# First attention of a two-layer transformer on 8 cores: places made as pairs of 32-row products, zero products at the first looks, fills ahead of the last looks, and the next stage's big loads issued seven steps later

**Profiler page.** The page is one execution under the profiler, slowest core; times in us unless marked ns, Lnnn a source line. Parts: engine busy times, 40 slices in busy tenths (PEclk is TensorE's granted clock), DMA queues, the critical chain, the costliest instruction groups (busy, mean ns, idle before and its releaser), DMA issues. The chain is left out here.

```text
span 868.5 us, 16234 instructions; the slowest of 8 cores (855.6 to 868.5 us)
## 1 busy us (share of the span) xinstructions
PE 778.8 (90%) x4800; PEld 378.2 (44%) x4819; DVE 471.5 (54%) x797; ACT 460.0 (53%) x998; POOL 165.3 (19%) x233
## 2 busy tenths in 40 slices
PE   5989999999996988888998998978799998997998
PEld 2544323232232444456555655743222222244898
DVE  3168787877840055565465455238978885015121
ACT  4346777878784713444446245332368787841221
POOL 5240201202143113221050330120100101105100
PEclk9899999999998999999999999999989999997999
DMA  7787500101036238000000000069200634008000
GB/s 144 135 157 125 81 2 2 26 2 28 1 65 152 37 110 224 1 1 1 1 2 2 1 1 2 1 105 163 28 1 1 112 147 159 15 1 218 2 2 13
DMA packets 55024, 49.19 MB, mean 57 GB/s; under 512 B 22313, under 2 KB 46014, under 8 KB 54942
## 3 DMA queue, kind: packets, MB, share of 16 engines
q1 hardware_dynamic: 54942, 48.16, 26.3%
HBM read 40.48 MB, written 6.05 MB: 54 GB/s over the span
## 5 line engine op out<-in xcount | busy, mean ns | idle before, releaser
L906 DVE TENSOR_REDUCE first_mx<-first_ps 128x2 f32<-128x1024 f32 (+4 forms) x136 | 144.2, 1097 | 40.9 <-PE first_ps L985 23.1
L877 ACT ACTIVATE first_prob<-first_ps 128x512 f32<-128x512 f32 (+4 forms) x272 | 135.4, 565 | 32.8 <-PE first_ps L1013 22.6
L906 DVE TENSOR_REDUCE last_mx<-last_ps 128x2 f32<-128x1024 f32 (+1 forms) x104 | 117.1, 1179 | 21.7 <-PE last_ps L985 21.2
L877 ACT ACTIVATE last_prob<-last_ps 128x512 f32<-128x512 f32 (+1 forms) x208 | 111.5, 598 | 26.4 <-PE last_ps L1013 25.6
L1013 PE MATMUL first_ps<-first_cross_qpack,first_cross_kpack 112*128 112x512 bf16 (+1 forms) x208 | 64.8, 391 | 9.0 <-ACT first_prob L877 7.8
L1013 PE MATMUL last_ps<-last_late_qpack,last_late_kpack 112*128 112x512 bf16 (+1 forms) x208 | 66.9, 394 | 3.5 <-ACT last_prob L877 2.2
L1028 PE MATMUL last_ps<-last_prob,all_late_vals 128*17 128x512 f32 (+3 forms) x536 | 59.3, 515 | 0.9 <-ACT last_work L861 0.9
L1028 PE MATMUL first_ps<-first_prob,first_cross_vals 128*17 128x512 f32 (+2 forms) x424 | 55.1, 590 | 0.3
L1013 PEld LDWEIGHTS first_ps<-first_cross_qpack,first_cross_kpack 112*128 112x128 bf16 (+1 forms) x208 | 18.0, 99 | 70.9 <-issue 66.2
L1013 PEld LDWEIGHTS last_ps<-last_late_qpack,last_late_kpack 112*128 112x128 bf16 (+1 forms) x208 | 16.9, 99 | 71.5 <-issue 69.7
L1973 PE MATMUL local_ps<-local_hnT,local_w 128*128 128x256 f32 (+1 forms) x192 | 44.6, 382 | 1.7 <-DVE local_hnT L1805 1.1
(11 more groups left out here) (337 smaller groups left out, 1283.6 us busy)
## 6 DMA issues: line engine op xcount, KB each, us to landing
tail_w<-in_L_ffn_W SPq DMA_DIRECT2D x8, 1024.0 KB, 9.6
first_cross_kpack<-cross_kspill SPq DMA_DIRECT2D x24, 200.1 KB, 5.9
last_late_kpack<-late_kspill SPq DMA_DIRECT2D x24, 200.1 KB, 7.8
moe_w<-in_L_ffn_W SPq DMA_DIRECT2D x8, 512.0 KB, 8.5
local_w<-in_L_ffn_w SPq DMA_DIRECT2D x2, 1364.0 KB
late_kspill<-first_beside_parts SPq DMA_DIRECT2D x6, 300.8 KB, 8.3
first_work<-first_den_spill SPq DMA_DIRECT2D x28, 64.0 KB, 2.1
first_cross_qpack<-cross_qspill SPq DMA_DIRECT2D x24, 64.0 KB, 3.6
```

Of the source, the lines that this page charges most:

```text
L877: nc.scalar.activation(prob[0:rows, i % PROBS, q0:T], ps[0:rows, SCORE_BANK + i % S2_RING, q0:T], ACT.Exp, scale=SCALE).then_inc(exp_done, 1)
L906: nc.vector.tensor_reduce(out, src, AX_X, ALU.max).then_inc(jobs.taken["dve"], 1)
```

**Old kernel.**

| stretch of core 4 (us) | length | PE busy | DVE busy | ACT busy | granted clock | DMA share |
|---|---|---|---|---|---|---|
| 48.6 to 63.6, looks with key and value fills | 15.0 | 14.35 | 11.79 | 7.16 | 0.89 | 0.88 |
| 63.6 to 87.6, looks with places | 24.0 | 24.00 | 20.20 | 15.49 | 1.00 | 0.78 |
| 87.6 to 95.7, group 0's maxima, last looks and places | 8.1 | 7.40 | 4.52 | 6.25 | 1.00 | 1.08 |
| 230 to 253, steps of self groups 2 and 3 | 23.0 | 20.93 | 15.87 | 15.83 | 1.00 | 0.07 |
| 253 to 285, steps with the late keys | 32.0 | 22.89 | 4.21 | 19.56 | 0.89 | 0.72 |
| 285 to 300, steps with late values | 15.0 | 15.00 | 0.49 | 13.38 | 1.00 | 0.24 |

**Computes.**

```python
# layer 0, attention: B=4, T=512, C=256, TC=1601 context rows of 128, H=16 heads of D=16
q = _heads(x @ Wq + bq); k = _heads(x @ Wk + bk); v = _heads(x @ Wv + bv)
att = einsum('bhqd,bhkd->bhqk', q, k) * scale
att = where(causal, att, -inf)
y = einsum('bhqk,bhkd->bhqd', softmax(att), v)
qc = _heads(x @ Wcq + bcq)
kc = _heads(cross_input @ Wck + bck); vc = _heads(cross_input @ Wcv + bcv)
attc = einsum('bhqd,bhkd->bhqk', qc, kc) * scale
y = y + einsum('bhqk,bhkd->bhqd', softmax(attc), vc)
x = x + y @ Wp + bp
# then: local attention with a gated FFN (2 layers), a second cross attention on the
# same context, and a top-2 mixture of 8 experts
```

**Patch.** Four things are changed, all in the first attention. (1) A place job makes two heads, hh and hh + 2, in two banks: for each of the three parts, two products that read only 32 rows each (those of the pair that the head lies in), where one product read all 128 rows; ScalarE copies both banks in one instruction. The 32 jobs become 16, the products stay 96. (2) Each look of group 0 (and of nothing else) has one zero product of 512 columns ahead of it, two for the first query tile. (3) In the opening the fills follow every second look and end with the 22nd, so that the last four looks of group 0, the maxima and the four extra looks have none beside them; the wait for the last fills moves from the first score to the end of the opening. (4) The handed-on loads stand seven steps later in SyncE's order (step 62 where it was 55); what they wait for is the same. The second attention's flow (`in_pairs` false) stays as it was, but for the place of that wait.

```diff
--- before.py
+++ after.py
@@ -53,12 +53,12 @@
 OWN_BANKS = [0, 1, 2, 3]
 DEN_BANK, SPREAD_BANKS = 5, [4, 6, 7, 5]
 LAG = 2
-LAST_LOOK = 53
+LAST_LOOK, HAND_ON = 53, 7
 PROBS = 11
 LEAD_SCORES = 3
 WEIGH_HALF = T // 2
 SPLIT_RING, PREP_RING = 4, 7
-SUMS, FILL_BANKS = 2, [4, 5, 6]
+SUMS, FILL_BANKS, PAIR_BANKS = 2, [4, 5, 6], [4, 6]
 WARM_UP, TILL_NEXT = 12, 14
 TAIL_HALF = T // 2
 KEY_CHUNK = 401
@@ -643,6 +643,7 @@
 
     at_step = {s: [] for s in range(-1, STEPS + 4)}
     unit_of, units, fills = {}, [], []
+    in_pairs = not groups[0][0].placed
     for b, more in enumerate(beside):
         it, w = more["attention"], more["weights"]
         if more["steps"] is None:
@@ -668,7 +669,8 @@
         split = Splitter(nc, ph, ph, max(u[3] for u in units), "beside")
         split.units = units
     for it in attentions:
-        fills += [(("place", it, c, kind, hh), "act") for c in range(CT) for hh in range(H // CT) for kind in "qk" if kind in it.placed]
+        heads = (0, 1, 4, 5) if in_pairs else range(H // CT)
+        fills += [(("place", it, c, kind, hh), "act") for c in range(CT) for hh in heads for kind in "qk" if kind in it.placed]
     for n in range(NGR):
         at_step[first_step[n] - 1].append((("mx", n), "act"))
 
@@ -683,11 +685,14 @@
     order = [job for s in range(-1, STEPS) for job in through_ring(s)]
     assert [j for j in order if j[0][0] == "mx"] == [(("mx", n), "act") for n in range(NGR)]
     jobs = Jobs(ph, order, RING_BANKS, ps, f"{name}_ring")
-    fill = Jobs(ph, fills, FILL_BANKS, ps, f"{name}_fill")
+    fill = Jobs(ph, fills, PAIR_BANKS if in_pairs else FILL_BANKS, ps, f"{name}_fill")
     lead = fills[0:HG] if groups[0][0].placed else []
     opening, more_fills = list(lead), fills[len(lead):]
+    spots, each = ((through[0] - 4) // 2, 2) if in_pairs else (len(through_ring(-1)), 1)
     for i, entry in enumerate(through_ring(-1)):
-        opening += [entry] + more_fills[len(more_fills) * i // len(through_ring(-1)):len(more_fills) * (i + 1) // len(through_ring(-1))]
+        opening.append(entry)
+        if i % each == each - 1 and i // each < spots:
+            opening += more_fills[len(more_fills) * (i // each) // spots:len(more_fills) * (i // each + 1) // spots]
 
     odd_copied = ph.sem("odd_copied")
 
@@ -760,8 +765,8 @@
                             pack(sp, beside[b]["attention"], "k", c, rows)
                 if s == NT:
                     setup["loads"](sp)
-                if "handed_on" in setup and s == first_step[1 + max(n for n in range(NGR) if groups[n][0] is setup["handed_on"][0])]:
-                    sp.wait_ge(s2_mm, HG * s)
+                if "handed_on" in setup and s == HAND_ON + first_step[1 + max(n for n in range(NGR) if groups[n][0] is setup["handed_on"][0])]:
+                    sp.wait_ge(s2_mm, HG * (s - HAND_ON))
                     for dst, src, done in setup["handed_on"][1]:
                         sp.dma_start(dst, src).then_inc(done, 16)
                 if s > NT and s % 3 == 0 and setup["prefetch"]:
@@ -849,8 +854,9 @@
                 elif job[0] == "place":
                     _, it, c, kind, hh = job
                     dst, bias = (it.qpack, 0.0) if kind == "q" else (it.kpack, store["ones_at"][0:ROWS, hh % 2:hh % 2 + 1])
-                    nc.scalar.activation(dst[0:ROWS, 8 * c + hh, 0:T], bank[0:ROWS, 0:T], ACT.Copy if kind == "q" else ACT.Identity,
-                                         bias=bias).then_inc(mine.taken["act"], 1)
+                    to, src = (dst[0:ROWS, 8 * c + hh, 0:T], bank[0:ROWS, 0:T]) if not in_pairs else \
+                        (dst[0:ROWS, 8 * c + hh:8 * c + hh + 3:2, 0:T], fill.two_banks(job)[0:ROWS, :, 0:T])
+                    nc.scalar.activation(to, src, ACT.Copy if kind == "q" else ACT.Identity, bias=bias).then_inc(mine.taken["act"], 1)
                 else:
                     copy_largest(lambda out, src: nc.scalar.activation(out, src, ACT.Copy), job[1], 0).then_inc(jobs.taken["act"], 1)
 
@@ -978,7 +984,12 @@
                     elif kind in it.placed and not it.causal and (qt, ch) == (0, 0):
                         for h in (g * HG + first, g * HG + first + 1):
                             pe.wait_ge(*fill.taken_at(("place", it, h // 8, kind, h % 8)))
+                    elif kind in it.placed and (qt, ch) == (0, 0):
+                        for h in (g * HG + first, g * HG + first + 1):
+                            pe.wait_ge(*fill.taken_at(("place", it, h // 8, kind, h % 8 - (h % 4 & 2))))
                 ring_free(pe, job)
+                if n == 0 and in_pairs:
+                    keep_warm(nc, jobs.two_banks(job)[:, 0, :], k, 2 if qt == 0 else 1)
                 for t, to in tiles:
                     for odd in range(2):
                         h, rows = g * HG + first + odd, slice(64 * odd, 64 * odd + LEADING * D)
@@ -1004,9 +1015,6 @@
                     pe.wait_ge(*jobs.taken_at(("mx", n)))
                 if kt == 0 and m == 1:
                     pe.wait_ge(odd_copied, n + 1)
-                if i == 0:
-                    for job, _ in fills[-len(FILL_BANKS):]:
-                        pe.wait_ge(*fill.taken_at(job))
                 if i >= S2_RING:
                     pe.wait_ge(exp_done, i - S2_RING + 1)
                 out = ps[0:rows, SCORE_BANK + i % S2_RING, :]
@@ -1054,8 +1062,13 @@
                     _, it, c, kind, hh = job
                     parts = setup["parts_of"](it, kind, c)
                     for part in range(3):
-                        ins = nc.tensor.matmul(bank[0:ROWS, 0:T], store["into"][kind][part][:, hh, :], parts[:, part, 0:T],
-                                               start=(part == 0), stop=(part == 2))
+                        if not in_pairs:
+                            ins = nc.tensor.matmul(bank[0:ROWS, 0:T], store["into"][kind][part][:, hh, :], parts[:, part, 0:T],
+                                                   start=(part == 0), stop=(part == 2))
+                        for other in range(2 * in_pairs):
+                            block = slice(D * (hh - hh % 2 + 2 * other), D * (hh - hh % 2 + 2 * other + 2))
+                            ins = nc.tensor.matmul(fill.two_banks(job)[0:ROWS, other, 0:T], store["into"][kind][part][block, hh + 2 * other, :],
+                                                   parts[block, part, 0:T], start=(part == 0), stop=(part == 2))
                 elif job[0] == "mx":
                     pe.wait_ge(max_split, 5 * (job[1] + 1))
                     for qt in range(NT):
@@ -1077,6 +1090,8 @@
                 make(job)
                 if groups[0][0].placed and job[0] == "look":
                     keep_warm(nc, ps[:, AV_BANK, :], k, 1)
+            for job, _ in fills[-len(fill.banks):]:
+                pe.wait_ge(*fill.taken_at(job))
             for i in range(NT):
                 ins = nc.tensor.matmul(ps[:, AV_BANK, i * P:(i + 1) * P], k["sum_rows"][:], k["onesb"][:],
                                        start=True, stop=True)
```

**Outcome.** The edit cost 0.91% of the run time.

The changed kernel takes 877.65 us (median of 9 runs, 875.32 to 883.6) beside 872.38 us for the kernel before; the ratio is 1.0091, 95% interval 1.0065 to 1.0118. It is slower, by about 8 us, where 11 us less were forecast. The ratio compares the executions in the faster of the chip's two states alone (before: 869.7 us), so it says 8 us where the two medians lie 5.3 us apart. The profiled execution took 883.6 us, the longest of the nine; its spans are 853.0 to 881.8 us, core 4 again the slowest.

What follows compares the result with a forecast made beforehand. It took the opening as bound by TensorE, VectorE close behind, and the late-key steps as held up by full DMA and spill waits, TensorE idling. 872.9 - 3.5 - 8 = 861.4 us; predicted 861.5 us, range 852 to 870 us.

Steps and rivals of the forecast that it cites:

- 3.5 us less in the opening: First attention, opening up to the first score: forecast 3 to 4 us shorter, booked as 3.5 us.
- 0 to 1 us: Opening up to group 0's last maximum: net gain booked after place savings, zero products and VectorE's load, 0 to 1 us.
- 10 us saved on the places: Place jobs in the opening: overlapping paired places should take 16 x 0.7 = 11 us instead of 32 x 0.65 = 21 us.
- 35 us of VectorE's work as the floor: Opening: 28 looks at 1.16 us and four remainders keep VectorE some 35 us, so little more can be gained.
- The way to the other side: Opening grows 10 us without overlap, loads move their stall to the local stage's start: 880 us; slower by over 1%: 0.07.
- The tail behind the last maximum: Last maximum to first score: 8.4 us should become about 5.3 us without places between.
- Pairs of 32-row products: Place jobs in the opening: products in two separate row blocks should overlap, 0.7 us for each of 16 jobs.
- Zero products: Ahead of group 0's looks in the opening: 32 products of 0.22 us should cost TensorE 7 us.
- The later loads: Steps with the late keys: loads issued behind all key spills should remove spill-buffer waits; 8 us booked of up to 12.

**Why the prediction was wrong.**

It forecast 861.5 us, from 3.5 us less in the opening and 8 us less in the steps with the late keys. The kernel took 877.65 us.

**The main cause.** Gathering the fills behind every second look and ahead of the last four looks makes the opening longer. With the fills spread evenly again, and all else of the change kept, the kernel goes from 1.0091 to 0.9979 of the time before, 9.8 us less, and the stretch from the first look to group 0's last maximum from 47.0 to 37.7 us (before: 39.0). Of these 9.2 us, 2.7 come back behind the last maximum, where 5 of the 16 pairs then stand.

The traces show what grew (means of the eight cores, first look to last maximum):

| kernel | length | TensorE busy | TensorE idle | VectorE busy | VectorE idle |
|---|---|---|---|---|---|
| before | 39.0 | 38.7 | 0.3 | 31.8 | 7.2 |
| changed | 47.0 | 41.8 | 5.2 | 31.8 | 15.1 |
| changed, fills even | 37.7 | 37.1 | 0.7 | 32.1 | 5.6 |

VectorE has the same work in all three. Before, and with even fills, TensorE hardly ever waits and its load is the length. In the changed kernel TensorE has 3.1 us more to do, and beyond that both engines wait for others: TensorE 2.3 us for ScalarE's copies of pairs (two or three fills follow each other, and there are two pairs of banks), 2.1 us for VectorE to free a look's banks, and 0.5 us for the copy of a value job. VectorE waits for the looks behind the fills: on core 0 of the changed kernel 1.74, 2.63, 0.58, 1.84 and 2.33 us ahead of looks between 70 and 93 us, 9.1 us in all.

**The step that failed: "0 to 1 us" for the opening up to the last maximum.** The prediction set 10 us saved on the places and 7 us of zero products against a stage of 38.6 us, with 35 us of VectorE's work as the floor. Measured: +7.9 us. First, it took the saving on all 32 places, but about 7 of them had stood behind the last maximum and now stand ahead of it. It booked the gain of this move in the tail and not its price here, so TensorE's busy time rose by 3.1 us where its own terms say 3 us less; part of that rise is the lower clock. Second, it had no term for engines that wait for each other, and TensorE's idle time rose from 0.3 to 5.2 us. The floor of 35 us was also too high: VectorE is busy for 31.8 us, with 26 looks and not 28. Two sums for two parts would have been nearer and still short: up to the end of the last place TensorE is busy for 37.9 us, behind it VectorE for 4.2 us, together 42.1 us of the 47.0 us.

**The step that was missing: the clock.** The prediction took 1.00 from the rows of before and never asked what the change would leave TensorE to do. On all eight cores of the changed kernel the clock is at its lower level when the first scores come (three take 1.49 us instead of 0.81 us), which adds 3.3 us between the first score and the first late key: 1.2 us on the three cores where it is up again within 3 us of the first score, 3.9 to 5.2 us on the five where that takes 11 to 14 us. On core 0 it fell between 90 and 96 us, when the places were over and TensorE was busy for 4.31 of 6 us; on core 4 it fell some 18 us earlier, among the places, and that core was the slowest, with 881.8 us. The Trainium skill, in "TensorE: Matmul & The Clock Gate", Part 1, says that the lower clock is the default and that activity lifts it. The fall on core 0 agrees with that; how much activity is enough these rows do not tell, for before the change the clock stayed 1.00 on core 6 with TensorE busy for 4.39 of 6 us.

**The way to the other side** that the prediction named did not come about: the 32-row products do overlap, and the loads did not move their stall behind the projection (564.2 us instead of 564.9). The opening up to the first score grew all the same, from 47.4 to 53.1 us, by the waits and the clock above.

**The tail behind the last maximum** was forecast 3.1 us shorter, as no place stands in it any more. It became 2.3 us shorter (8.4 to 6.1 us). The mechanism was right; the half clock took some of the gain (the 16 products of mx took 1.04 us instead of 0.62 us).

**Pairs of 32-row products** were forecast to overlap, 0.7 us a pair. They do: two pairs took 1.50 us, and one pair 0.85 us, as a single place did before. The Trainium skill, in "TensorEngine Tiling (Array Packing)", Key Properties, says that different tiles of the array can run products in parallel; the trace agrees. With the pairs undone, the looks take 52.4 us instead of 47.0 us. Yet the time is only 0.26% longer (1.0117 instead of 1.0091, the intervals overlap): they are a gain of the stage, hardly one of the kernel.

**Zero products** were forecast to cost 7 us. Without them the time does not measurably change (1.0073, interval 1.0044 to 1.0102, beside 1.0091). They take their time, but without them the clock fell to 0.50 by 72 us on all eight cores and stayed there for 28.4 us of the stage (9.6 us with them), and the looks still took 46.4 us.

**The later loads** were forecast at 8 us, and that was right where it stood alone, for the reason that was given: with this one change the kernel took 861.35 us beside 869.1 us, ratio 0.9916, the steps from the first late key to the projection fell from 51.4 to 43.8 us, and ScalarE's waits for a spill buffer (3.1 to 7.7 us on each core before) were gone. In the changed kernel only 4.1 us of the 7.6 us arrive. Most of the rest is one wait, of TensorE for VectorE's remainder of the last key, here on core 0 of the changed kernel:

```profile
284.40 2.05 PE L345 MATMUL first_ps<-first_late_kv_wv,first_ctxT 128*128 128x256 f32 x4 [3.09 <-DVE first_beside_rest L267]
```

It takes 3.2 us on the mean of the cores (1.3 to 4.9), with the later loads alone 1.2 us (0.4 to 2.4), and the clock reads 0.61 on core 0 between 282 and 288 us. VectorE itself is held there by the DMA that brings back the softmax sums (`first_den`); core 1 of the changed kernel, then of the kernel with the later loads alone:

```profile
283.43 0.25 DVE L925 RECIPROCAL first_den<-first_den 128x16 f32<-128x16 f32 x1 [10.22 <-DMA first_den<-first_work]
...
267.73 0.25 DVE L919 RECIPROCAL first_den<-first_den 128x16 f32<-128x16 f32 x1 [5.07 <-DMA first_den<-first_work]
```

Why this DMA comes back later in the changed kernel stays open.

**What stays open.** With later loads, pairs and zero products, and the fills even, the kernel stands at 0.9979, with the later loads alone at 0.9916, 5.5 us apart. The traces, one execution of each, put 4.4 us of the difference into steps that begin at the half clock, 2.7 us into the steps with the late keys, and 1.4 us behind the projection. Which of pairs and zero products is behind it was not run apart.

**What to carry to other kernels.**

When two engines share a stage nearly evenly, the order of the work is part of its cost: sum each engine's load for every part between two fixed points, take the larger in each, and add these up. Read the result as a floor (42.1 us here, where 47.0 were measured): jobs that come in bunches make both engines wait for each other's banks and copies. A job that is moved out of one stretch has to be booked in the stretch that it moves to, and what it leaves behind may be too little to keep TensorE's clock up. Changes that come together should be run one by one: here one of four was worth 7 to 8 us and the others hid it.

**What the runs showed of the hardware that was not expected.**

TensorE's granted clock can stay at its lower level while TensorE is busy all the time. On core 4 of the changed kernel it read 0.50 (1.2 GHz) from 78 to 90 us with PE busy for 12.00 of 12 us, and without zero products it read 0.50 from 72 to 84 us with 12.00 of 12 us (core 0); what TensorE did there were 32-row place products, 48-row looks and, in the first case, zero products. With places of 128 rows, paired or single, it read 1.00 on all eight cores for as long as places were made. Before the change it read 1.00 even where PE was busy for 4.39 of 6 us (core 6, 90 to 96 us). The runs with 128-row places differ from the changed kernel in two things, in the rows that the products read and in having fewer gaps. The run with evenly spread fills has the 32-row places with few gaps (TensorE idle for 0.7 us of 37.7 us up to the last maximum, instead of 5.2 us of 47.0), and there the clock read 1.00 on all eight cores from the first place to the last maximum. So 32-row places alone do not bring it down. Whether 128-row places with the gaps of the changed kernel would keep it up was not run, so the cause of the early fall stays open.

The order of six 32-row products in two row blocks did not matter: 1.51 us for twelve with the heads one after the other, 1.50 us with them in turn. The place of the blocks did: these twelve lie in two row blocks, six products in each. Where one pair reads the first two blocks and the next pair the last two, twelve products are spread over four blocks and took 1.10 us (core 4 of the changed kernel):

```profile
70.70 1.10 PE L1070 MATMUL first_ps<-first_prob,first_work 32*112 32x512 bf16 x12
```
